# Two deformable convolution layers on eight cores: a shorter first slice, split loads, one matmul for the statistics, and the usual path of a branch placed first

## The chip, the cores and the metric

The kernel runs on the 8 cores of one Trainium2 chip. Each core makes one eighth of the output and talks to no other core. The time is the device time of the slowest core, in microseconds (us). A core has five engines that run their own instruction streams in order and wait for each other by semaphores: TensorE (PE; its weight loads are listed as PEld), VectorE (DVE), ScalarE (ACT), GpSimd (POOL) and SyncE (SP), which issues most of the DMAs.

## The reference

The input x is 2 x 32 x 64 x 64 (images, channels, height, width), all in float32.

```python
def layer0(v):                                   # v = groupnorm(x), one group per channel
    off = conv3x3(v, offset_w) + offset_b        # 4 points x (dx, dy) for each pixel
    attn = softmax(conv3x3(v, weight_w) + weight_b, over the 4 points)
    agg = sum_k attn[k] * bilinear(v, pixel + off[k])
    y = conv1x1(agg, proj_w)
    return gelu(batchnorm(y) * gamma + beta)     # statistics over both images
x = x + layer0(groupnorm(x))
x = x + layer1(groupnorm(x))                     # deformable 3x3 convolution, 9 taps with mask
```

The statistics of the batch norm need all of both images, so every core computes layer 0 for both images and layer 1 for its own quarter of one image.

## The kernel before, in words

**First stage.** A core loads its own image (`raw`, 128 partitions: 32 channels x 4 quarters of the rows), a copy laid out for the 3x3 convolution (`conv_x` to `xc`), the pixels' 5x5 neighbourhoods (`win_x` to `win`, in six loads), and a pack of constants (`early`). VectorE takes the statistics of `raw` in two halves (`statistics`, L1448). TensorE brings the four quarters of each channel together with four matmuls (`combine`, L781; float32 takes two passes, so the trace shows x8). VectorE makes mean and variance of them (`aggregate`, L1156), GpSimd the power -0.5 (`invert`), VectorE the scale and shift (`finish_affine`) and the scaled weights of the convolution (`scale_weights`, `end_weights`, L1330).

**Slices.** The convolution of layer 0 (`convolve0`, L854, then `turn_slice`, L866) is done in five slices, `SLICES`: a quarter of the work each for the last three, an eighth each for the first two. `(n, i0, i1)` is the quarter and the range of its four chunks. From what a slice gives, VectorE and ScalarE make the weights of the 25 neighbours of each pixel in twelve steps (`next_window_weights`, k = 0 to 11; ScalarE's part is `exps0`).

**Windows.** 32 pairs of tiles follow (`for r in range(NPAIR)`). VectorE multiplies the neighbourhoods with the weights (`weigh_windows`, L1413, into one of three `wprod` buffers), TensorE turns and sums them (`sum_windows`, L890, 14 matmuls), ScalarE copies the sums, TensorE folds them (`fold_y`). Slice m's convolution is woven into the pairs by the table `CONV_FROM`, the twelve steps by the table `OPS_AT`: `OPS_AT[r][m]` lists the steps that VectorE issues behind pair r. The statistics of the other image are taken behind pair 2.

**Branch.** If an offset was larger than 2 pixels (`far_flag`), layer 0 is done again by gathers. With the inputs used here it is not. Every engine loads the flag (`is_far`) and jumps over the code of that fallback, which stands between the windows and layer 1.

**Layer 1.** The batch norm's statistics are brought together by `combine(3, ...)` and `aggregate`, the group norm's by `combine(4, ...)`. Convolution, a table of rows written to DRAM, 32 gathers by GpSimd and the weighting follow. A second flag (`is_off`, L375) guards a second fallback, at the end. SyncE waits until the output is stored, loads that flag, and the program ends when all engines have met (L113).

## Time and profile before

| | us |
|---|---|
| median of 3 runs | 220.98 (220.63 to 221.22) |
| the profiled execution: its time | 219.4 |
| its span, first to last instruction of the slowest core (core 2) | 217.5 |
| spans of the other cores | 214.3 to 217.3 |

| engine | busy us | share of the span |
|---|---|---|
| PE | 160.9 | 74% |
| DVE | 138.6 | 64% |
| ACT | 45.2 | 21% |
| POOL | 39.1 | 18% |

The shares are means over stages with different limits: up to 24 us the first loads and the first slice, up to 121 us the windows, up to about 151 us the start of layer 1, and then the gathers. A row of a timeline is one instruction, or several alike (x8), with its start, its duration and, in brackets, how long its engine had been idle and what ended that.

### The profile page before, as it was taken

The page shows a single profiled execution, that of the slowest core. Times are in us where ns is not written, and L with a number is a line of the kernel's source. Part 1 is how long each engine was busy: PE and PEld are TensorE (multiplying, and loading weights), DVE is VectorE, ACT ScalarE, POOL GpSimd, SP SyncE. Part 2 cuts the span into 40 slices and gives each one's busy share as a digit, 9 for nine tenths or more (in the row PEclk, how much of TensorE's full clock was granted, in tenths as well). Part 3 has the DMA queues.
Part 4 walks back from the last instruction along what each step waited for, and adds up shares of the span by engine and source line. Part 5 has one row for each costly group of instructions (what it writes and reads, how often), then busy time and mean ns, then how long its engine had stood idle before and what let it go on. Part 6 is the DMA issues. An engine that isn't in the chain of part 4 may idle for free.

```text
span 217.5 us, 3151 instructions; the slowest of 8 cores (214.3 to 217.5 us)
## 1 busy us (share of the span) xinstructions
PE 160.9 (74%) x1286; PEld 102.9 (47%) x1287; DVE 138.6 (64%) x224; ACT 45.2 (21%) x94; POOL 39.1 (18%) x42
## 2 busy tenths in 40 slices
PE   7375297936999659995999288988679448578652
PEld 2331283634667546684878235773224223334531
DVE  0322999479985998599995166569274757436510
ACT  2004131150116111340211251461204000000100
POOL 2010000300000000000000011000665656356610
PEclk9757589995899999997999979999957995879688
DMA  6999999900000000000000000074111011011100
GB/s 168 243 342 274 311 224 377 291 33 3 0 0 3 0 0 3 5 0 3 0 3 3 9 3 0 3 254 150 51 34 33 29 48 38 26 39 39 44 28 17
DMA packets 6911, 17.03 MB, mean 78 GB/s; under 512 B 930, under 2 KB 3622, under 8 KB 6776
## 3 DMA queue, kind: packets, MB, share of 16 engines
q1 hardware_dynamic: 5720, 14.28, 21.7%
q0 software_dynamic: 1024, 2.10, 3.3%
q10 hardware_dynamic: 144, 0.35, 0.9%
q8 instruction: 14, 0.23, 0.4%
q14 instruction: 9, 0.07, 0.1%
HBM read 14.40 MB, written 2.33 MB: 77 GB/s over the span
## 4 chain that ended last, share of the span: by engine, by line
PE 37%; DVE 19%; issue 15%; POOL 13%; DMA 11%; ACT 2%; POOLq 1%; SPq 1%; DVEq 0%
PE ps_x L890 17%; DVE wprod L1413 8%; POOL got L511 7%; POOL win L511 5%; PE ps_pair L854 5%; DMA win<-table,idx 4%; DMA raw_ahead<-in_x 3%; DMA got<-table,idx 3%; PE ps_pair L781 1%; PE ps_raw L854 1%; PE ps_raw L1043 1%; DVE stats L1448 1%; PE ps_later L749 1%; PE ps_pair L733 1%; DMA table<-xc 1%
## 5 line engine op out<-in xcount | busy, mean ns | idle before, releaser
L890 PE MATMUL ps_x<-early,wprod 128*128 128x128 f32 (+1 forms) x448 | 59.5, 291 | 20.4 <-DVE wprod L1413 19.2
L890 PEld LDWEIGHTS ps_x<-early,wprod 128*128 128x128 f32 (+1 forms) x448 | 51.8, 143 | 31.3 <-DVE wprod L1413 18.7
L1413 DVE TENSOR_TENSOR wprod<-win,wwgt 128x1600 f32<-128x1600 f32 x32 | 57.3, 1819 | 0.1
L505 POOL TENSOR_TENSOR aff<-mv,power 128x1 f32<-128x1 f32 x4 | 3.7, 934 | 126.9 <-DVE mv L1157 126.9
L511 POOL DMA_INDIRECT got<-table,idx x16 | 17.2, 1076 | 28.2 <-DMA table<-xc 19.3
L607 ACT ACTIVATE ysumT<-ps_x 128x512 f32<-128x512 f32 x16 | 9.5, 596 | 56.8 <-PE ps_x L890 56.8
L1027 PE MATMUL ps_x<-early,prod 128*128 128x128 f32 x32 | 6.9, 353 | 16.8 <-DVE prod L1430 16.8
L511 POOL DMA_INDIRECT win<-table,idx x16 | 16.8, 1050 | 12.7 <-DMA win<-table,idx 6.8
L1027 PEld LDWEIGHTS ps_x<-early,prod 128*128 128x128 f32 x32 | 4.4, 171 | 18.5 <-DVE prod L1430 18.5
L854 PE MATMUL ps_pair<-xc,wscaled 112*32 112x512 f32 (+1 forms) x96 | 12.4, 612 | 0.0
L1004 PE MATMUL ps_pair<-win 64*64 64x352 f32 x80 | 10.4, 595 | 1.8 <-DVE vprod L1305 1.1
L1004 PE MATMUL ps_later<-win 64*64 64x352 f32 x80 | 10.0, 577 | 1.3 <-issue 0.6
L1430 DVE TENSOR_TENSOR prod<-win,wgt 128x512 f32<-128x512 f32 x4 | 2.8, 692 | 12.7 <-DMA win<-table,idx 12.7
L1430 DVE TENSOR_TENSOR prod<-got,wgt 128x512 f32<-128x512 f32 x4 | 2.8, 692 | 10.4 <-DMA got<-table,idx 10.4
L1017 PEld LDWEIGHTS ps_x<-early,vprod 128*128 128x128 f32 x48 | 5.8, 154 | 4.7 <-issue 2.7
L1017 PE MATMUL ps_x<-early,vprod 128*128 128x128 f32 x48 | 7.5, 298 | 0.6 <-DVE vlast L1315 0.3
L596 ACT ACTIVATE vprod<-vprod,early 128x128 f32<-128x128 f32 (+1 forms) x25 | 7.8, 462 | 0.3
L655 ACT ACTIVATE xc<-ps_x 128x384 f32<-128x384 f32 x4 | 2.0, 490 | 27.3 <-PE ps_x L1027 27.3
L1448 DVE BATCH_NORM_STATS2 stats<-raw_ahead 128x6 f32<-128x512 f32 x6 | 3.8, 682 | 5.9 <-DMA raw_ahead<-in_x 5.9
L1388 DVE TENSOR_TENSOR vprod<-vprod 128x1600 f32<-128x1600 f32 (+1 forms) x5 | 7.5, 1492 | 0.2
L1305 DVE TENSOR_TENSOR vprod<-ps_pair,rhat 128x704 f32<-128x704 f32 x8 | 7.1, 884 | 0.0
L1305 DVE TENSOR_TENSOR vprod<-ps_later,rhat 128x704 f32<-128x704 f32 x8 | 7.1, 884 | 0.0
(166 smaller groups left out, 193.2 us busy)
## 6 DMA issues: line engine op xcount, KB each, us to landing
win<-in_win_x SPq DMA_DIRECT2D x6, 640.0 KB, 20.8
win<-in_win_x SPq DMA_DIRECT2D x6, 320.0 KB, 18.8
xc<-in_conv_x SPq DMA_DIRECT2D x1, 1848.0 KB, 22.6
table<-xc SPq DMA_DIRECT2D x3, 468.0 KB
later<-in_later SPq DMA_DIRECT2D x2, 582.0 KB, 25.1
xc<-in_conv_x SPq DMA_DIRECT2D x1, 1120.0 KB, 11.4
raw_ahead<-in_x SPq DMA_DIRECT2D x2, 516.0 KB, 11.9
table<-xc SPq DMA_DIRECT2D x1, 702.0 KB
```

The source lines that it names most:

```text
L511: pool.indirect_dma_start(into[t][:, s * P:(s + 1) * P], None, tab, bass.IndirectOffsetOnAxis(ap=idx[:, slot, k:k + 1], axis=0),).then_inc ...
L596: nc.scalar.activation(hat[:, 0:2 * n, s], rel[:, 0:2 * n], ACT.Abs, bias=step[:, SIDE - 1 - s:SIDE - s]).then_inc(hat_abs, 1)
L607: nc.scalar.activation(ysumT[:, c % SUMS, :], sum_bank[c % 2], ACT.Copy).then_inc(ysumT_copied, 1)
L854: last = nc.tensor.matmul(conv_bank[m][32 * j:32 * (j + 1), i0 * P:i1 * P], wscaled[0:XPART, b, dy, :], rows, start=(dy == 0), stop=(dy == 2))
L890: last = nc.tensor.matmul(sum_bank[c % 2][0:m, t * P:(t + 1) * P], wprod[r % WPRODS][:, at + a:at + a + m], idn[:], start=(q == 0), stop=( ...
L1004: nc.tensor.matmul(ps_dense[n % 2][W * r:W * (r + 1), h * GPIX:h * GPIX + WROWS * C], chat[g % 2][W * h:W * (h + 1), pair, slot * P + W * ...
L1017: nc.tensor.matmul(bank[:, P:2 * P], vprod[:, t % 2, r, :], idn[:], start=(r == 0), stop=(r == HALF - 1), is_transpose=True)
L1027: last = nc.tensor.matmul(bank[:, 0:P], prod[:, t % 2, q * P:(q + 1) * P], idn[:], start=(q == 0), stop=(q == CORNERS - 1), is_transpose=True)
L1305: nc.vector.tensor_tensor(dst, ps_dense[pair_number(0, t, pair) % 2][:].rearrange("p (d n) -> p d n", d=2)[:, :, 0:WROWS * C].rearrange("p ...
L1388: made["hats"] = mark(nc.vector.tensor_tensor(square, side[:, N:2 * N, :].unsqueeze(3).broadcast_to([P, N, SIDE, SIDE]), side[:, 0:N, :].u ...
L1413: nc.vector.tensor_tensor(wprod[r % WPRODS].rearrange("p (k n c) -> p k n c", k=PAIR, c=C), taps, wwgt[:, m % 2, w:w + PAIR * WIN].rearran ...
L1448: return nc.vector.bn_stats(stats[:, 2 * b + h, :], raw[:, b, h * GPIX:(h + 1) * GPIX])
```

## The change

- `SLICES` begins with one chunk and three, in place of two and two. TensorE turns slice 0 while slice 1 is under way, and does slice 2 ahead of the first pair instead of at pairs 2 to 4. Slice 0's steps work in the (still unused) `got` buffer, so that slice 1's can overlap them.
- `OPS_AT` issues slice 1's last steps together behind pair 1, slice 2's behind pairs 3 to 6 (before 5 to 7), and those of slices 3 and 4 in three portions, the first one pair later than before.
- The load of `raw` is split into halves, with a semaphore each. `early` is split into `early` and `middle`. `conv_x` is sent with 128 partitions instead of 112, and the second part of its first image ahead of the second pair of window loads.
- For the statistics each partition now makes its own mean and mean of squares (`settle`, two instructions of VectorE), and one matmul with 1/4 on the matching channels averages them over the quarters (`combine`); `aggregate` is a copy and two instructions.
- The flag is turned round (`near_flag`) and loaded at pair 30. The near case is the first block behind the branch and holds layer 1. The `Else` block behind it holds the fallback and a second copy of layer 1.
- SyncE loads the flag of the second fallback before it waits for the output's stores.

```diff
-SLICES = [(0, 0, 2), (0, 2, 4), (1, 0, 4), (2, 0, 4), (3, 0, 4)]
+SLICES = [(0, 0, 1), (0, 1, 4), (1, 0, 4), (2, 0, 4), (3, 0, 4)]
...
-CONV_FROM = {2: 2, 3: 8, 4: 16}
-OPS_AT = {0: {1: range(0, 5)}, 1: {1: range(5, 8)}, 2: {1: range(8, 10)}, 3: {1: range(10, 12)},
+CONV_FROM = {3: 8, 4: 16}
+OPS_AT = {0: {1: range(0, 5)}, 1: {1: range(5, 12)}, 3: {2: range(0, 5)}, 4: {2: range(5, 9)}, 5: {2: range(9, 10)},
...
-            sp.dma_start(raw[:, 0, :], x[0]).then_inc(x_in[0], 16)
+            sp.dma_start(raw[:, 0, 0:GPIX], x[0, :, 0:GPIX]).then_inc(x_half_in, 16)
+            sp.dma_start(raw[:, 0, GPIX:RAWN], x[0, :, GPIX:RAWN]).then_inc(x_in[0], 16)
             load_conv(0)
             load_windows(0)
-            load_windows(1)
             load_conv(1)
             sp.dma_start(raw[:, 1, :], x[1]).then_inc(x_in[1], 16)
+            load_windows(1)
             load_windows(2)
...
+            def settle(count, of=stats):
+
+                nc.vector.bn_aggr(local[:], of[:, 0:count, :]).then_inc(chain[0], 1)
+                at["step"] += 1
+                dve.wait_ge(chain[0], at["step"])
+                nc.vector.scalar_tensor_tensor(out=local[:, 1:2], in0=local[:, 0:1], scalar=local[:, 0:1], in1=local[:, 1:2],
+                                               op0=ALU.mult, op1=ALU.add).then_inc(stats_in, 1)
...
                 pe.wait_ge(stats_in, n)
-                m = 6 * (z - a)
-                for q in range(Q):
-                    last = nc.tensor.matmul(bank[:, q * m:(q + 1) * m], wheel[:, C * q:C * q + P],
-                                            stats[:, a:z, :].rearrange("p j n -> p (j n)"), start=True, stop=True)
-                last.then_inc(stats_mm, 1)
+                nc.tensor.matmul(bank[:, 0:2], share, local[:], start=True, stop=True).then_inc(stats_mm, 1)
...
+            with dve.If(near):
+                layer1()
+            chain[0], at["step"] = dve_step, taken
+            with dve.Else():
+                fallback()
+                layer1()
```

**Places where instructions move.** The first is TensorE's beginning: statistics (L781, now L816), the shifts of the weights (L833, now L866), the slices' convolutions (L854, now L887, into `ps_raw` for slice 0 and `ps_pair` for the rest), the turns (L866, now L899) and the first sum (L890, now L923). Before:

```order
L781 MATMUL ps_pair<-stats,early 128x12 [waits stats_in,early_in]
L781 MATMUL ps_pair<-stats,early 128x12 x3
L833 MATMUL ps_pair<-early,shifts 32x96 [waits shifts_in]
L854 MATMUL ps_raw<-xc,wscaled 32x256 [waits xc_in0,weights_in0]
L854 MATMUL ps_raw<-xc,wscaled 32x256 x11
L854 MATMUL ps_pair<-xc,wscaled 32x256 [waits xc_in0,weights_in0]
L854 MATMUL ps_pair<-xc,wscaled 32x256 x11
L866 MATMUL ps_o<-early,conv_out 128x128 [waits conv_sb]
L866 MATMUL ps_o<-early,conv_out 128x128
L866 MATMUL ps_later<-early,conv_out 128x128 [waits conv_sb]
L866 MATMUL ps_later<-early,conv_out 128x128
L890 MATMUL ps_x<-early,wprod 128x128 [waits win_used]
```

And in the changed kernel:

```order
L816 MATMUL ps_pair<-local,early 128x2 [waits stats_in,early_in]
L866 MATMUL ps_pair<-early,shifts 32x96 [waits shifts_in]
L887 MATMUL ps_raw<-xc,wscaled 32x128 [waits xc_in0,weights_in0]
L887 MATMUL ps_raw<-xc,wscaled 32x128 x11
L887 MATMUL ps_pair<-xc,wscaled 32x384 [waits xc_in0,weights_in0]
L887 MATMUL ps_pair<-xc,wscaled 32x384 x3
L899 MATMUL ps_o<-early,conv_out 128x128 [waits conv_sb]
L887 MATMUL ps_pair<-xc,wscaled 32x384 x8
L899 MATMUL ps_later<-early,conv_out 128x128 [waits conv_sb]
L899 MATMUL ps_later<-early,conv_out 128x128 x2
L887 MATMUL ps_pair<-xc,wscaled 32x512 [waits xc_in1,conv_sb,xc_in0,weights_in0]
L887 MATMUL ps_pair<-xc,wscaled 32x512 x11
L923 MATMUL ps_x<-early,wprod 128x128 [waits win_used]
```

Slice 0's turn moved ahead of two thirds of slice 1, and slice 2's twelve matmuls, with a wait for the second part of `conv_x` (`xc_in1`), stand ahead of the first sum. The second place is VectorE from pair 12 on, where slice 3's steps begin (the reduction into `wsoft` is k = 0, `wprod` is a pair). Before:

```order
L1439 BN_STATS stats<-ps_later 128x6 [waits y_mm]
L1413 TENSOR_TENSOR wprod<-win,wwgt 128x1600 [waits win_summed,win_in2]
L1350 TENSOR_REDUCE wsoft<-ps_later 128x16 [waits conv_mm]
L1352 TENSOR_TENSOR vprod<-ps_later,early 128x128
L1359 TENSOR_TENSOR wshift<-ps_later,wsoft 128x64 [waits dve_step]
L1365 TENSOR_TENSOR vprod<-vprod,early 128x128 [waits dve_step,logit]
L1368 TENSOR_REDUCE far<-vprod 128x1 [waits conv_read]
L1413 TENSOR_TENSOR wprod<-win,wwgt 128x1600 [waits win_summed,win_in2]
L1372 TENSOR_REDUCE wsoft<-wshift 128x16 [waits gate]
L1375 RECIPROCAL wsoft<-wsoft 128x16 [waits dve_step]
L1378 TENSOR_TENSOR vprod<-wshift,wsoft 128x64 [waits dve_step]
L1413 TENSOR_TENSOR wprod<-win,wwgt 128x1600 [waits win_summed,win_in2]
```

And in the changed kernel:

```order
L1503 BN_STATS y_sums<-ps_later 128x6 [waits y_mm]
L1477 TENSOR_TENSOR wprod<-win,wwgt 128x1600 [waits win_summed,win_in2] x2
L1414 TENSOR_REDUCE wsoft<-ps_later 128x16 [waits conv_mm]
L1416 TENSOR_TENSOR vprod<-ps_later,middle 128x128
L1423 TENSOR_TENSOR wshift<-ps_later,wsoft 128x64 [waits dve_step]
L1429 TENSOR_TENSOR vprod<-vprod,middle 128x128 [waits dve_step,logit]
L1432 TENSOR_REDUCE far<-vprod 128x1 [waits conv_read]
L1477 TENSOR_TENSOR wprod<-win,wwgt 128x1600 [waits win_summed,win_in2]
L1436 TENSOR_REDUCE wsoft<-wshift 128x16 [waits gate]
L1439 RECIPROCAL wsoft<-wsoft 128x16 [waits dve_step]
L1442 TENSOR_TENSOR vprod<-wshift,wsoft 128x64 [waits dve_step]
L1448 TENSOR_TENSOR vprod<-vprod 128x320 [waits dve_step,hat_in]
```

One pair more stands ahead of the wait for `conv_mm`, and none any more between k = 9 and k = 11 (before there was one). The third place is VectorE's end of the windows, with the flag, the branch and the first rows behind it. Before:

```order
L1413 TENSOR_TENSOR wprod<-win,wwgt 128x1600 [waits win_summed,win_in5] x4
L370 TENSOR_LOAD far_flag [waits far_known]
L1439 BN_STATS stats<-ps_raw 128x6 [waits y_mm]
L1498 COMPARE_AND_BRANCH
L1503 MEMSET soft 128x4 [waits later_in]
L1202 TENSOR_TENSOR coord<-ps_later,later 128x48 [waits again_conv_mm]
```

And in the changed kernel:

```order
L1477 TENSOR_TENSOR wprod<-win,wwgt 128x1600 [waits win_summed,win_in5] x2
L379 TENSOR_LOAD near_flag [waits far_known]
L1477 TENSOR_TENSOR wprod<-win,wwgt 128x1600 [waits win_summed,win_in5] x2
L1503 BN_STATS y_sums<-ps_raw 128x6 [waits y_mm]
L1722 COMPARE_AND_BRANCH
L1208 BN_AGGR local<-y_sums 128x2 [waits y_stats,later_in]
L1211 SCALAR_TENSOR_TENSOR local<-local 128x1 [waits dve_step]
L1217 COPY mv<-ps_later 128x2 [waits stats_mm]
L1218 SCALAR_TENSOR_TENSOR whole<-mv 128x1 [waits dve_step]
```

The flag's load moved up two pairs, and what stands behind the branch is layer 1's statistics instead of the fallback.

## Rows read from the trace of the kernel before

**Rows 1.** Timeline, 0 to 24 us (start, us, engine, line, operation, [idle before]).

```profile
1.20 0.41 SPq L433 DMA_DIRECT2D xc<-in_conv_x  x1
...
5.14 1.29 SPq L436 DMA_DIRECT2D xc<-in_conv_x  x1
...
7.02 1.29 DVE L1448 BATCH_NORM_STATS2 stats<-raw_ahead 128x6 f32<-128x512 f32 x2 [5.87 <-DMA raw_ahead<-in_x]
8.45 1.78 PE L781 MATMUL ps_pair<-stats,early 128*128 128x12 f32 x8 [3.23 <-DVE stats L1448]
...
12.98 2.79 PE L854 MATMUL ps_raw<-xc,wscaled 112*32 112x256 f32 x24 [0.36 <-DVE wscaled L1330]
...
18.26 0.67 PE L866 MATMUL ps_o<-early,conv_out 128*128 128x128 f32 x2
...
18.96 0.19 DVE L1350 TENSOR_REDUCE wsoft<-ps_o 128x8 f32<-128x32 f32 x1 [5.76 <-PE ps_o L866]
...
23.98 1.82 DVE L1413 TENSOR_TENSOR wprod<-win,wwgt 128x1600 f32<-128x1600 f32 x1
```

**Rows 2.** DMA issues: KB each, median us from issue to landing.

```profile
xc<-in_conv_x SPq DMA_DIRECT2D x1, 1120.0 KB, 11.4
...
xc<-in_conv_x SPq DMA_DIRECT2D x1, 56.0 KB, 17.6
```

**Rows 3.** Timeline of VectorE, 22 to 100 us.

```profile
25.72 0.18 DVE L1350 TENSOR_REDUCE wsoft<-ps_later 128x8 f32<-128x32 f32 x1
...
35.78 1.82 DVE L1413 TENSOR_TENSOR wprod<-win,wwgt 128x1600 f32<-128x1600 f32 x1
38.68 0.38 DVE L1156 BATCH_NORM_AGGREGATE mv<-ps_pair 128x2 f32<-128x48 f32 x1 [1.08 <-PE ps_pair L781]
...
44.88 0.22 DVE L1350 TENSOR_REDUCE wsoft<-ps_later 128x16 f32<-128x64 f32 x1 [3.88 <-PE ps_later L866]
...
67.67 0.22 DVE L1350 TENSOR_REDUCE wsoft<-ps_later 128x16 f32<-128x64 f32 x1 [2.26 <-PE ps_later L866]
...
78.63 7.03 DVE L1413 TENSOR_TENSOR wprod<-win,wwgt 128x1600 f32<-128x1600 f32 x4
```

**Rows 4.** Timeline of all engines, 86 to 130 us.

```profile
86.14 1.75 PE L890 MATMUL ps_x<-early,wprod 128*128 128x128 f32 x14
...
101.99 1.82 DVE L1413 TENSOR_TENSOR wprod<-win,wwgt 128x1600 f32<-128x1600 f32 x1
...
119.25 0.60 ACT L607 ACTIVATE ysumT<-ps_x 128x512 f32<-128x512 f32 x1 [2.96 <-PE ps_x L890]
...
119.97 1.28 ACT L639 ACT_TABLE_LOAD   x1
...
120.47 0.70 DVE L1439 BATCH_NORM_STATS2 stats<-ps_raw 128x6 f32<-128x512 f32 x1 [3.45 <-PE ps_raw L915]
```

**Rows 5.** Timeline of PE and table of stretches, about 49.5 to 56.3 us.

```profile
53.26 3.21 PE L890 MATMUL ps_x<-early,wprod 128*128 128x128 f32 x14 [2.04 <-DVE wprod L1413]
...
49.50:56.30 6.80, 4.75 (x23) 3.77 (x21) 6.60 (x8) 0.00 (x0) 0.00 (x0) 0.50 0.00 0
```

**Rows 6.** The chain that ended last, 115 to 130 us (start, us, what).

```profile
120.55 2.91 issue
123.46 0.06 DVEq L1519
...
123.66 1.06 PE ps_later L781 x8
...
124.74 0.60 DVE mv L1156
```

**Rows 7.** By line: flag loads (L375) and the program's last instructions (L113).

```profile
L375 ACTq TENSOR_LOAD <-off_flag x1: 292/292/292, 213.6 to 213.6; - x1
L375 SPq TENSOR_LOAD <-off_flag x1: 465/465/465, 216.6 to 216.6; - x1
...
L113 SPq DRAIN  x1: 13/13/13, 217.3 to 217.3; - x1
```

More of the change, by code:

```diff
@@ L109, in parts, with build @@
     return views
-def build(nc, x, conv_x, win_x, table_own, table_other, early, later, columns, out):
+def build(nc, x, conv_x, win_x, table_own, table_other, early, middle, later, columns, out):
     with ExitStack() as ctx:
@@ L491, in _ @@
                 store(g)
+            flag = is_off(sp)
             for g in range(NG1):
                 sp.wait_ge(stored[g], 16)
-            with sp.If(is_off(sp)):
+            with sp.If(flag):
                 for g in range(NG1):
@@ L520, in _, with fallback @@
             invert(2, 1)
-            with pool.If(is_far(pool)):
+            near = is_near(pool)
+            def fallback():
                 for n, (b, g) in enumerate(AGAIN):
@@ L623, in _, with fallback @@
                     copy_sums0(r // 2)
-            with act.If(is_far(act)):
+            near = is_near(act)
+            def fallback():
                 for n in range(len(AGAIN)):
@@ L724, in _ @@
+            with act.If(near):
+                layer1()
+            with act.Else():
+                fallback()
+                layer1()
         @block.tensor
@@ L851, in convolve0 @@
                     row = 8 * v + 16 * (j // 2) + j % 2 + dy + 2 * i0
[L852 removed]
+                    at = xc[0:P, b, row * W:row * W + 1]
                     rows = bass.AP(at.tensor, at.offset, [at.ap[0], [2 * W, i1 - i0], [32 * W, 2], [1, W]])
[L854 removed]
+                    last = nc.tensor.matmul(conv_bank[m][32 * j:32 * (j + 1), i0 * P:i1 * P], wscaled[0:P, b, dy, :], rows,
                                             start=(dy == 0), stop=(dy == 2))
@@ L920, in _ @@
             pe.wait_ge(early_in, 16)
-            combine(1, 0, 2, first_stats)
+            combine(1, first_stats)
             turn_shifts(0)
-            for m in range(2):
-                for dy in range(3):
-                    convolve0(m, dy)
-            for m in range(2):
-                turn_slice(m)
+            for dy in range(3):
+                convolve0(0, dy)
+            convolve0(1, 0)
+            turn_slice(0)
+            for dy in range(1, 3):
+                convolve0(1, dy)
+            turn_slice(1)
+            for dy in range(3):
+                convolve0(2, dy)
             for r in range(NPAIR):
+                if r == LOAD_AT:
+                    near = is_near(pe)
                 sum_windows(r)
+                if r == 1:
+                    turn_slice(2)
                 for m, at in CONV_FROM.items():
@@ L1138, in _ @@
+            with pe.If(near):
+                layer1()
+            with pe.Else():
+                fallback()
+                layer1()
         @block.vector
@@ L1446, in statistics @@
             def statistics(b, h):
-                return nc.vector.bn_stats(stats[:, 2 * b + h, :], raw[:, b, h * GPIX:(h + 1) * GPIX])
+                return nc.vector.bn_stats(stats[:, h, :], raw[:, b, h * GPIX:(h + 1) * GPIX])
             def all_statistics(b):
+                if b == 0:
+                    dve.wait_ge(x_half_in, 16)
+                    mark(statistics(0, 0))
                 dve.wait_ge(x_in[b], 16)
-                for h in range(2):
-                    last = statistics(b, h)
-                last.then_inc(stats_in, 1)
+                if b:
+                    mark(statistics(b, 0))
+                link(statistics(b, 1))
+                settle(2)
             nc.vector.memset(idle[:], 0.0).then_inc(idle_zero, 1)
@@ L1522, in _ @@
-            finish_affine(3, 2)
-            def add_layer0(b):
-                for h in range(2):
-                    j = 2 * b + h
-                    dve.wait_ge(gelu, j + 1)
-                    view = raw[:, b, h * GPIX:(h + 1) * GPIX]
-                    nc.vector.tensor_tensor(view, view, yq[:, j, :], ALU.add).then_inc(added, 1)
-                for h in range(2):
-                    dve.wait_ge(added, 2 * b + h + 1)
-                    last = statistics(b, h)
-                last.then_inc(stats_in, 1)
```

807 lines of the change are left out of this document (424 added, 383 removed).

## The prediction

> **What bounds the kernel now.** I read the timeline from the start, then VectorE's idle gaps in the windows, then the chain at the branch, then the end.
>
> The first stage is one line of waits [rows 1]: image, statistics, scaled weights, convolution, turn, VectorE's steps, first pair at 23.98 us. The reader should see that the turn of the first slice (18.26) stands behind the convolution of the second.
>
> From 23.98 to 121 us VectorE sets the pace: a pair costs 7.03/4 = 1.76 us, and I count 1.74 where rows overlap. Its gaps name TensorE each time: 1.08 for the other image's statistics, 3.88 for slice 2, 2.26 for slice 3 [rows 3], and the same 2.26 again for slice 4. At 101.99 the last eight pairs begin; from there TensorE's 14 matmuls a pair, the folds and copies make the end (18.5 us to the last statistics at 120.47) [rows 4]. The change leaves that stretch alone.
>
> At the branch VectorE ends at 120.47 + 0.70 = 121.17, and its next instruction (line 1519) comes at 123.46, though nothing it waits for ends in between: 2.29 us that the chain puts under "issue" [rows 6]. After 151 us the gathers rule, which the change doesn't touch. The program ends with SyncE: flag load at 216.6, last drain at 217.3 [rows 7].
>
> **First stage: -3.4.** The statistics of the image's second half start when it lands and take 1.29/2 = 0.65 less than both; one matmul replaces four (1.78/4 = 0.45, so -1.33); `settle` adds 0.45 (0.25 for the aggregation, a guess below the 0.38 of the four times longer one [rows 3], and 0.2 for a tiny instruction with its wait, no less than the 0.18 of the reduction); `aggregate` grows by 0.1. Together -1.43: the convolution, which waited for its weights until 12.98, could start at 11.55. But it also needs `conv_x`, which lands 11.4 us after its issue at 1.20, at 12.6 [rows 1, 2]. With 128 partitions for 112 it grows by a seventh. Behind the image (7.0) it takes 5.6 us, so +0.8: 13.4. No row shows how the engines share the added rows: the bounds are 12.6 (they travel beside the others) and 14.2 (twice my value, for the split image and the extra issue ahead of it); I take 13.4, by bytes. So the start moves 0.4 later, and the whole gain of the statistics is hidden by this load.
>
> Then the order pays. Slice 0 has half the columns: 2.79/2 = 1.4. A third of slice 1 follows: 2.79 x 1.5/3 = 1.4. One turn for two: 0.35. The copy lies beside the third. 13.4 + 3.15 = 16.55, where the reduction started at 18.96: -2.4. The steps up to the first pair took 5.02. What a chunk costs there: two chunks take 35.78 - 25.72 less three pairs (5.22) and two statistics (1.2) = 3.6; four take 78.63 - 67.67 less three pairs = 5.7 [rows 3]; so 1.05 a chunk, and one chunk less leaves 3.95. First pair at 20.5: -3.4. `middle` adds no wait: it follows `early` on ScalarE's queue and is wanted after 11 us, and both together are what `early` was.
>
> **Windows up to pair 24 (78.0 us before): -6.8.**
> - Slice 2 done early: -3.88. Its cover: it waits for the rest of `conv_x`, now at 5.14 + 17.6 = 22.7 [rows 1, 2], and takes twice slice 0's old 2.79, so it is done by 28.4 even without the load's new place. VectorE asks for it behind pair 3, at 20.5 + 4 pairs (7.0) + slice 1 (4.7) + the other image's statistics (1.2 + 0.45) = 33.9. Queued behind it on TensorE are the first sums, which VectorE needs first for pair 3's buffer, at 32. If that cover went, the 3.9 would come back one for one.
> - The other image's matmul is one instead of four, and its result is read a pair's steps later: -1.08.
> - Slices 3 and 4: one more pair ahead of the wait, so 1.74 of each 2.26 is filled: -3.5. That the pair's buffer is free follows from three buffers: its sum is two back.
> - Slice 1 has a chunk more: +1.05. `settle` and the longer `aggregate`: +0.6.
>
> **Branch and batch norm: -2.7.** From 121.17 to the aggregate at 124.74 it was 3.57, and the aggregate took 0.60 + 0.2. Now: no jump, `settle` 0.45, a matmul of 1.06/4 = 0.27, 0.25 for handing over, and three small instructions, 0.6: with 0.1 for the branch 1.67 for 4.37 [rows 6]. No row shows a branch that is not taken on VectorE; its cost is between 0 and the 2.29 of the taken one. I take 0.1: ScalarE's taken but shorter jump in the same place left no gap (its last copy ends at 119.25 + 0.60, its table load behind the jump starts at 119.97) [rows 4], so the test itself is cheap.
>
> **Group norm ahead of layer 1: -0.3.** The same exchange, 1.06 - 0.27 - 0.45 [rows 6]. **The end: -0.45.** SyncE's flag load of 0.465 leaves the path behind the stores [rows 7].
>
> A rule that speaks against the change stands in the Trainium skill, "Runtime: NRT & Kernel Launch", section "Instruction fetch mechanics": a taken branch out of the fetched window stalls for the fetch of its target. VectorE's 2.29 us agree with it. By that rule each engine now stalls once at the very end, where it leaps over the Else block. What the rows make of such a leap: ScalarE, last of the engines, loads its flag at 213.6 + 0.3, and with a stall of 2.29 is through at 216.2; SyncE, without its own load, is through at about 216.85. So the leap costs nothing, with 0.6 us to spare, and 0 also if there is no stall.
>
> **Sum.** -3.4 - 6.8 + 1.5 - 2.7 - 0.3 - 0.45 = -12.15. The profiled execution took 219.4 (span 217.5); the median of the runs is 220.98, 1.6 more. I take the difference off the median: 208.8.
>
> **Rivals.**
> - *The load binds harder.* `conv_x` lands at 15 or later on the slowest core. For: it is already the last input but one, and the split image adds an issue. Against: bytes alone give 13.4. All of the stage shifts by 1.6 or more: 210.5.
> - *The lower clock bites.* Two or three more stretches like 49.5 to 56.3 fall where VectorE waits for TensorE: +1.5 to +4: 211.5 to 213.
> - *The branch doesn't do what it should.* The untaken branch stalls like the taken one, or the leap at the end comes last: 2.3 back, 211.1. For: on VectorE only a stall is seen. Against: ScalarE's row.
> - *Slower than before.* In the windows TensorE stays at the lower level: each pair's sum costs 1.46 more, and once TensorE is the one waited for, all of it shows. It decides from 12.15/1.46, some nine pairs, on; at twelve pairs beyond my one the time is 208.8 + 17.5 = 226. For: the 6.8 us stretch exists. Against: TensorE now has fewer pauses, and a sum at 86 us took 1.75 behind pauses like these [rows 4].
>
> **How the numbers follow.** My forecast 0.66 (its own range 206.5 to 211: the load's 12.6 to 14.2, the clock's 0 to 2.5); load 0.08; clock 0.13; branch 0.08; slower 0.03; nothing gained in sum, by several small losses, 0.02. The range 205.5 to 213.5 takes in the first four, 205.5 being no cost of the clock, the load at 12.6 and a little of TensorE's last stretch. Within 0.3% (0.7 us) is about what can't be told from no change. Faster 0.95, same 0.02, slower 0.03.
>
> **What would show it.** The first convolution starts on a DMA wait near 13.4, the first pair near 20.5; VectorE's 3.88 and 1.08 are gone and 2.26 is about 0.5; pair 24 is at about 93; under 1.2 us between the last layer-0 statistics and the batch norm's matmul; SyncE ends on its store. Wrong would be a slice 2 whose convolution holds up the first sums past 32 us, a new wait of VectorE for ScalarE in slice 1's steps (all behind one pair now; I count none), or a granted clock of 0.5 over most of 30 to 60 us.

## The result and the profile after

The changed kernel takes 212.3 us (median of 4 runs, 211.53 to 213.28) against 221.04 (220.63 to 221.22): a ratio of 0.961, 95% interval 0.957 to 0.965. It is faster, by 8.7 of the 12.15 us forecast. The time lies in the range 205.5 to 213.5, but above the 206.5 to 211 of the likeliest case. The rival "the lower clock bites" gave this time (211.5 to 213), but by stretches in the windows alone. A loss in layer 1 that neither forecast nor rival had is part of it: with that loss removed (18 warm-up matmuls, below) the time is 210.5. So it lies in the rival's range in part by luck.

Where it went shows a table by stage, in us. The boundaries are the start of the first pair's product on VectorE, the start of the last `y_statistics` (line 1503), the copies of the two combined statistics (`aggregate` for the batch norm, then for the group norm), the issue of the last table store, and the end. The second column takes the slowest core of each profile (core 2 before, core 0 after), the third the mean over eight cores. The last is the mean for the version with all warm-up matmuls, to which the experiments come.

| stage | forecast | slowest core | mean of cores | all warm-ups, mean |
|---|---|---|---|---|
| start to first pair | -3.4 | 23.98 to 20.57: -3.4 | -3.6 | -3.6 |
| to the last statistic | -6.8 + 1.5 | 96.49 to 93.30: -3.2 | -3.6 | -6.4 |
| to the batch norm's aggregate | -2.7 | 4.27 to 1.86: -2.4 | -3.0 | -3.0 |
| to the group norm's aggregate | -0.3 | 6.59 to 6.39: -0.2 | -0.2 | -0.6 |
| to the last table issue | 0 | 17.41 to 21.25: **+3.8** | **+1.3** | 0.0 |
| to the end | -0.45 | 68.76 to 68.13: -0.6 | +1.1 | +0.2 |
| sum | -12.15 | -6.0 | -8.0 | -13.5 |

The slowest cores add up to -6.0 and not to -8.7 because the profiled execution before (219.4) was 1.6 below its median, and the one after (213.28) 1.0 above.

The forecast's step that failed is the clock's: +1.5 in the windows, nothing behind them. It cost 3.1 in the windows and 1.3 in the start of layer 1 (3.8 on the slowest core).

**First stage**, timeline of core 0 (start, duration, operation, idle before), and the load from its issue to its landing:

```profile
13.51 1.50 PE L887 MATMUL ps_raw<-xc,wscaled 128*32 128x128 f32 x24 [0.77 <-DMA xc<-in_conv_x]
16.74 0.18 DVE L1414 TENSOR_REDUCE wsoft<-ps_o 128x4 f32<-128x16 f32 x1 [3.42 <-PE ps_o L899]
20.57 1.82 DVE L1477 TENSOR_TENSOR wprod<-win,wwgt 128x1600 f32<-128x1600 f32 x1
```
```profile
xc<-in_conv_x SPq DMA_DIRECT2D x1, 1280.0 KB, 11.7
```

As forecast the convolution now waits for its load, on all eight cores, and starts at 12.65 to 14.22, 13.32 on the mean core (before 13.60); the first turn is read 2.2 us earlier than in [rows 1] and the first pair comes at 20.57.

**Windows**, VectorE's waits on core 0 that answer to [rows 3], with the last statistic of [rows 4]:

```profile
56.40 0.70 DVE L1503 BATCH_NORM_STATS2 y_sums<-ps_later 128x6 f32<-128x512 f32 x1 [0.89 <-PE ps_later L950]
61.08 0.23 DVE L1414 TENSOR_REDUCE wsoft<-ps_later 128x16 f32<-128x64 f32 x1 [0.52 <-PE ps_later L899]
79.84 0.70 DVE L1503 BATCH_NORM_STATS2 y_sums<-ps_o 128x6 f32<-128x512 f32 x1 [2.31 <-PE ps_o L950]
84.52 0.23 DVE L1414 TENSOR_REDUCE wsoft<-ps_later 128x16 f32<-128x64 f32 x1 [0.52 <-PE ps_later L899]
101.33 0.70 DVE L1503 BATCH_NORM_STATS2 y_sums<-ps_pair 128x6 f32<-128x512 f32 x1 [0.29 <-PE ps_pair L950]
113.87 0.70 DVE L1503 BATCH_NORM_STATS2 y_sums<-ps_raw 128x6 f32<-128x512 f32 x1 [4.42 <-PE ps_raw L950]
```

Between 24 and 112 us these are all: the 3.88 and 1.08 are gone, each 2.26 is 0.52. Behind the 2.31 at 79.84 and part of the 4.42 stands TensorE. The four waits of line 1503, 0.89, 2.31, 0.29 and 4.42, are 3.1 us longer in sum than in the version with all warm-up matmuls below (core 2: 0.69, 0.69, none and 3.45). TensorE's table of stretches (length, busy time of PE, PEld, DVE, ACT and POOL, granted clock, DMA) has the lower level, 0.50 of 2.4 GHz, twice, and its timeline a pause ahead of each:

```profile
74.00:76.00 2.00, 2.00 (x14) 0.92 (x12) 2.00 (x3) 0.00 (x0) 0.00 (x0) 0.50 0.00 0
98.00:100.00 2.00, 2.00 (x11) 1.86 (x10) 2.00 (x2) 0.00 (x0) 0.00 (x0) 0.50 0.00 0
```
```profile
72.47 2.66 PE L923 MATMUL ps_x<-early,wprod 128*128 128x128 f32 x14 [2.89 <-DVE wprod L1477]
95.91 4.91 PE L923 MATMUL ps_x<-early,wprod 128*128 128x128 f32 x28 [2.89 <-DVE wprod L1477]
```

The reader should see the pause of 2.89 in brackets, and behind it a sum of 2.66 where 1.75 is usual [rows 4], and 4.91 for two.

**Branch and start of layer 1.** VectorE's timeline, then TensorE's, then the last three stretches of the table, all of core 0:

```profile
114.67 0.26 DVE L1208 BATCH_NORM_AGGREGATE local<-y_sums 128x2 f32<-128x24 f32 x1
115.73 0.16 DVE L1217 COPY mv<-ps_later 128x2 f32<-128x2 f32 x1 [0.54 <-PE ps_later L816]
```
```profile
115.33 0.35 PE L816 MATMUL ps_later<-local,early 128*128 128x2 f32 x2 [1.61 <-DVE local L1211]
115.55 2.32 PE L777 MATMUL ps_x<-idle 128*128 128x512 bf16 x10
119.89 0.41 PE L821 MATMUL ps_later<-raw_ahead,later 128*128 128x64 f32 x2 [2.02 <-DVE raw_ahead L1605]
...
123.33 2.44 PE L801 MATMUL ps_raw<-raw_ahead,later 128*32 128x330 f32 x20
126.49 1.93 PE L850 MATMUL ps_raw<-xn,later 128*32 128x512 f32 x8 [0.72 <-DVE xn L1629]
```
```profile
115.73:122.12 6.39, 4.11 (x30) 2.12 (x32) 4.00 (x12) 2.93 (x4) 0.55 (x1) 0.90 0.00 1
122.12:143.37 21.25, 19.82 (x176) 12.26 (x176) 12.19 (x36) 6.83 (x13) 0.55 (x1) 0.79 0.28 89
143.37:211.50 68.13, 43.98 (x329) 22.16 (x321) 34.26 (x61) 8.50 (x18) 33.89 (x32) 0.81 0.14 39
```

No jump is left on VectorE: 0.10 between the statistic's end (113.87 + 0.70) and the next instruction, where it was 2.29, within the 2.91 of `issue` [rows 6]. But TensorE's ten warm-up matmuls (line 777) now run at full clock and are done at 117.87; it idles 2.02 to the turn, and the granted clock falls at 120.9 for 10.2 us. The stretch 122.12 to 143.37 keeps TensorE busy for 19.8 of its 21.25 us at a mean clock of 0.79. That is the added 3.8.

Before the change the last of these matmuls ended just ahead of the turn (core 2):

```profile
126.62 2.13 PE L740 MATMUL ps_x<-idle 128*128 128x512 bf16 x6 [0.22 <-issue]
129.08 0.41 PE L788 MATMUL ps_later<-raw_ahead,early 128*128 128x64 f32 x2 [0.33 <-DVE raw_ahead L1530]
```

The place of the fall differs by core. The pause of 1.61 ahead of the combination (line 816) is there on all eight. On cores 3 to 7 the clock falls about 1 us behind its end, and the turn comes after a pause of 0.57 to 0.84. On cores 0 to 2 it doesn't fall there, and falls behind the 2.02.

**The end**, core 0:

```profile
207.67 0.28 ACT L692 ACTIVATE ysumT<-ps_raw 128x128 f32<-128x128 f32 x1 [2.21 <-PE ps_raw L1089]
207.98 0.54 SPq L497 DMA_DIRECT2D out<-ysumT  x1
```

From this copy to the end it is 3.58 us on the mean core, 4.03 before: SyncE's flag load [rows 7] is off the path, and the leap over the Else block costs nothing. On core 0 it takes time: from flag load to drain VectorE, TensorE and GpSimd need 3.5, 3.8 and 3.0 us (core 2 before: 0.6, 0.7 and 0.5; ScalarE 0.8 and 0.7). But the last of them, TensorE, drains at 209.3, ahead of SyncE's 211.2.

### The profile page after: what moved, and what is told of

It reads as the page before. It is cut to its first block, busy times and chain, and to the rows that moved or that the text cites. A ratio compares the mean times of both kernels' runs of the same rounds, so it can differ in the third digit from the quotient of the medians.

```text
span 211.5 us, 3120 instructions; the slowest of 8 cores (206.5 to 211.5 us)
## 1 busy us (share of the span) xinstructions
PE 158.6 (75%) x1263; PEld 100.2 (47%) x1263; DVE 140.5 (66%) x236; ACT 45.3 (21%) x94; POOL 39.0 (18%) x42
## 4 chain that ended last, share of the span: by engine, by line
PE 32%; DVE 26%; DMA 13%; POOL 13%; issue 10%; ACT 2%; SPq 2%; POOLq 1%; DVEq 0%
PE ps_x L923 15%; DVE wprod L1477 12%; POOL got L522 7%; DMA xc<-in_conv_x 6%; POOL win L522 6%; PE ps_pair L887 4%; DMA win<-table,idx 4%; DVE vprod L1452 3%; DMA got<-table,idx 3%; DVE vprod L1457 2%; PE ps_later L786 1%; DMA table<-xc 1%; PE ps_raw L1089 1%; PE ps_raw L1024 1%; DVE stats L1512 1%
## 5 line engine op out<-in xcount | busy, mean ns | idle before, releaser
L923 PE MATMUL ps_x<-early,wprod 128*128 128x128 f32 (+1 forms) x448 | 57.6, 287 | 12.7 <-DVE wprod L1477 12.7
L923 PEld LDWEIGHTS ps_x<-early,wprod 128*128 128x128 f32 (+1 forms) x448 | 51.0, 141 | 22.8 <-issue 11.3
L887 PE MATMUL ps_pair<-xc,wscaled 128*32 128x512 f32 (+1 forms) x96 | 15.5, 752 | 1.2 <-DMA xc<-in_conv_x 1.2
L1050 PE MATMUL ps_later<-win 64*64 64x352 f32 x80 | 11.0, 630 | 1.1 <-DVE vprod L1368 0.5
L1063 PE MATMUL ps_x<-early,vprod 128*128 128x128 f32 x48 | 7.0, 282 | 1.3 <-issue 0.8
L1063 PEld LDWEIGHTS ps_x<-early,vprod 128*128 128x128 f32 x48 | 5.1, 141 | 5.9 <-issue 4.1
L1452 DVE TENSOR_TENSOR vprod<-vprod 128x1600 f32<-128x1600 f32 (+1 forms) x4 | 6.9, 1716 | 0.0
L1375 DVE TENSOR_TENSOR vprod<-vprod 128x640 f32<-128x640 f32 x8 | 6.6, 830 | 0.3
## 6 DMA issues: line engine op xcount, KB each, us to landing
xc<-in_conv_x SPq DMA_DIRECT2D x1, 1280.0 KB, 11.7
```

Source lines behind the costliest of these rows:

```text
L887: last = nc.tensor.matmul(conv_bank[m][32 * j:32 * (j + 1), i0 * P:i1 * P], wscaled[0:P, b, dy, :], rows, start=(dy == 0), stop=(dy == 2))
L923: last = nc.tensor.matmul(sum_bank[c % 2][0:m, t * P:(t + 1) * P], wprod[r % WPRODS][:, at + a:at + a + m], idn[:], start=(q == 0), stop=( ...
L1050: nc.tensor.matmul(ps_dense[n % 2][W * r:W * (r + 1), h * GPIX:h * GPIX + WROWS * C], chat[g % 2][W * h:W * (h + 1), pair, slot * P + W * ...
L1063: nc.tensor.matmul(bank[:, P:2 * P], vprod[:, t % 2, r, :], idn[:], start=(r == 0), stop=(r == HALF - 1), is_transpose=True)
L1375: nc.vector.tensor_tensor(vprod[:, t % 2, 0:half, :], vprod[:, t % 2, 0:half, :], vprod[:, t % 2, HALF:WROWS, :], ALU.add).then_inc(v_adde ...
L1452: made["hats"] = mark(nc.vector.tensor_tensor(square, side[:, N:2 * N, :].unsqueeze(3).broadcast_to([P, N, SIDE, SIDE]), side[:, 0:N, :].u ...
```

## Experiments

Each time stands beside runs of the kernel before on the same chip (medians 220.66 to 220.91), with its ratio to them.

**18 warm-up matmuls.** Theory: what is lost in layer 1 is the clock, behind TensorE's pause. Rival: layer 1's code in its new place is fetched or fed later.

```diff
-WARM = (10, 9)
+WARM = (18, 9)
```

> The change with the warm-up matmuls behind the fourth combination of statistics raised from 10 to 18 (their results are read by nobody). Theory, the clock: in the changed kernel the 10 matmuls run at full clock and end 2.02 us before the turn of the wide copies, TensorE idles there, the granted clock falls to 0.50 at 120.9 and layer 1's region selection and convolution run at it for 10.2 us on the slowest core. Eight more matmuls of about 0.23 us each fill the 2.02 us, so the stretch from the group norm's aggregate to the last table issue, 17.45 to 21.25 us over the eight cores in the changed kernel, goes back to about the 17.4 of the kernel before on most cores, and the time from 212.3 to 209.5 to 210.5. Rival, the place of the code or of other traffic: layer 1's code is reached earlier and is fetched or fed later, whatever TensorE did ahead of it; then the stretch stays at 17.5 to 21.3 and the time at 212.3. If the matmuls end too late the turn is later by up to 0.3 us.

Measured: 210.5 us, 0.956 (0.953 to 0.960). The stretch to the last table issue takes 17.38 to 17.48 on all eight cores. TensorE, core 0:

```profile
112.68 4.04 PE L777 MATMUL ps_x<-idle 128*128 128x512 bf16 x18
117.02 0.41 PE L821 MATMUL ps_later<-raw_ahead,later 128*128 128x64 f32 x2 [0.29 <-DVE raw_ahead L1605]
...
119.63 1.36 PE L801 MATMUL ps_raw<-raw_ahead,later 128*32 128x330 f32 x20
121.71 1.06 PE L850 MATMUL ps_raw<-xn,later 128*32 128x512 f32 x8 [0.72 <-DVE xn L1629]
```

With 0.29 for 2.02 ahead of the turn the same twenty matmuls take 1.36 for 2.44. Nothing else was changed, so the rival falls: the added stretch is the clock.

**And 6 ahead of the combination.**

```diff
+                keep_warm(6, ps_x[0])
                 combine(3, later_stats)
```

> As the run before, with 6 more warm-up matmuls just ahead of the fourth combination of statistics, whose results are read by nobody either: they fill the pause of about 1.6 us between the last window's work and the combination. Theory, the clock: the cores that fall to 0.50 at about 115 (core 4: 115.2 to 125.4) fall because of this pause, so they keep the full clock too, and the stretch from the group norm's aggregate to the last table issue is about 17.4 us on all eight cores: 209 us. If the six matmuls run behind the statistics that they should run beside, the combination is later by up to 0.5 us. Rival, code or traffic: unchanged at 212.3, or more by what the added matmuls delay the combination.

Measured: 209.5 us, 0.949 (0.946 to 0.953). No core falls to the lower level at 113 to 120 any more (three of eight did in the run before); from one aggregate to the next it takes 6.18 to 6.20 on all cores, where it was 6.18 to 6.89. This closes the 1.6 us pause, worth up to 0.7 a core; the two intervals overlap by a hair, so by time alone it is not shown.

**Warm-up matmuls in the windows.**

```diff
+                if r in (16, 24):
+                    keep_warm(12, ps_raw)
                 sum_windows(r)
```

> The change with 12 warm-up matmuls ahead of the sums of the windows 16 and 24, whose results are read by nobody. On the slowest core TensorE's granted clock is 0.50 from 73.1 to 76.5 and from 97.0 to 100.4 in the changed kernel, behind its pauses ahead of these windows, about 1.8 and 1.3 us lost. Theory, the clock: if the pauses are filled the clock stays full, and the start of the last statistic, 113.87 on that core, comes 2 to 3 us earlier: 209.5 to 210.5 us. Rival: the windows are bound by their transfers and by the other engines' copies, TensorE has slack there, or the added 12 matmuls (about 2.8 us at full clock for each place) push the sums later by as much as the clock gave back; then 212.3, up to 213.5 if they push.

Measured: 207.34 us, 0.940 (0.936 to 0.944), a larger gain than expected. From the first pair to the last statistic (length, PE, PEld, DVE, ACT, POOL busy, clock):

```profile
21.16:111.17 90.01, 79.59 (x693) 58.06 (x685) 82.31 (x99) 22.22 (x48) 2.08 (x1) 0.98 0.25 85
```

On the eight cores 89.99 to 90.56 for 91.60 to 94.80. So the windows' true gain is 96.5 - 90.0 = 6.5, and the clock had taken 3.1 of it back. The layer's stretch is still 17.4 to 21.3 here: the two places lose separately. Of the median's gain of 5.0 the windows explain 2.9; in the profile the part behind the tables is shorter too (66.3 for 67.9 on the mean core), for which no run shows a cause.

**Convolution input with 112 partitions.**

```diff
-    conv_x = np.zeros((B, P, XROWS0, W), np.float32)
+    conv_x = np.zeros((B, XPART, XROWS0, W), np.float32)
```

> The change with its convolution input put back from 128 to 112 partitions, as in the kernel before. In the changed kernel the first convolution waits on all eight cores for this input (0.77 to 1.89 us) and starts at 12.65 to 14.22. Theory, bytes: the load is an eighth smaller, its landing up to 0.8 us earlier, and the time about 211.6. Rival: the added partitions travel beside the others, or the start of the transfer and not its size sets the landing; then the convolution starts at the same time and the time stays at 212.3, within 0.3%.

Measured: 211.76 us, 0.960 (0.957 to 0.963), the same as the change.

```profile
xc<-in_conv_x SPq DMA_DIRECT2D x1, 1120.0 KB, 11.6
```
```profile
13.35 1.51 PE L888 MATMUL ps_raw<-xc,wscaled 112*32 112x128 f32 x24 [0.86 <-DMA xc<-in_conv_x]
```

An eighth fewer bytes land after 11.6 instead of 11.7 us, and the convolution starts at 13.40 on the mean core, 13.32 with 128 partitions. By these numbers the added partitions travel beside the others.

**All warm-up matmuls**: the 18, the 6 and the two twelves, and twelve more at pair 2.

```diff
-                if r in (16, 24):
+                if r in (2, 16, 24):
```

> All warm-up matmuls of the runs before together, and 12 more ahead of the sum of pair 2, where TensorE pauses 3.6 us and the granted clock falls to 0.50 from about 30 to 34 or longer on most cores. Theory, the clock: the gains add. The windows' 12 and 12 gave 5.0 us against the changed kernel's median, with the stretch from the group norm's aggregate to the last table issue still at 17.4 to 21.3; the 18 behind the fourth combination put it to 17.4 on all cores. So 207.3 less about 1 to 2 for that stretch, less about 1 for the one ahead of pair 2: 204.5 to 206. Rival: pauses that are filled ahead move the fall to a later place (with the windows filled it shows at 112 to 117 where it didn't before), so that the sum of the stretches at the lower level stays: 207.3.

Measured: 206.36 us (205.91 to 206.76), 0.936 (0.933 to 0.938): the fastest of all, beating both kernels. Core 2, at full clock up to the tables, in the table of stretches:

```profile
21.13:111.15 90.02, 81.45 (x711) 58.55 (x711) 82.32 (x99) 22.20 (x48) 2.08 (x1) 1.00 0.26 85
...
119.13:136.51 17.38, 15.95 (x176) 10.75 (x175) 11.99 (x35) 6.83 (x13) 0.55 (x1) 1.00 0.34 108
```

It lies between the two expectations. The gain over the version with the windows' twelves is 1.0, but the two intervals overlap. The rows have it behind the windows: the stretch to the last table issue takes 17.4 for 18.3 on the mean core, the windows 90.27 for 90.19. So pair 2's twelve give nothing; in the run before, cores at the lower level from 30.6 to 37.6 or from 31.8 to 42.2 took 90.01 too. On core 4 here the clock still falls, from 45.0 to 51.8, and the windows take 91.83.

The table's last column is this version: 13.5 us by the cores' mean, where the forecast without its clock term is 13.65. The kernel before was not run with warm-up matmuls. It loses to the clock too: from the last statistic to the batch norm's aggregate two of its cores take 4.27 and the others, where the lower level sets in at the combination, 4.64 to 5.26. So a part of the 13.5 is its clock's: an estimate, from how far its mean lies above its best cores up to the group norm's aggregate, is 1 us.

**The old branch.** Near jumps again; one statistics matmul, flag load and all else as changed.

```diff
-            with dve.If(near):
-                layer1()
...
-            with dve.Else():
+            with dve.If(near):
                 fallback()
-                layer1()
+            layer1()
```

(the same on the other engines, with the flag's test turned to `is_gt`)

> The change with its branch as in the kernel before: a flag for far, the fallback alone in the If, layer 1 once behind it, so that the near case jumps on every engine. Flag load, settle and the one matmul stay as in the change. Theory of the prediction: the jump costs VectorE 2.29 us, so from the start of the last statistic to the batch norm's aggregate it takes about 4.1 instead of 1.86 us, and nothing is regained at the end (-0.45 there was SyncE's flag load). By that alone 214.6. With the clock's theory: the pause of the jump comes ahead of the warm-up matmuls, the granted clock falls there and is full again when layer 1 selects its region, as in the kernel before, so the stretch to the last table issue goes from 17.45 to 21.25 back to 17.4, 1.3 on the mean core and 3.8 on the slowest: 211 to 213.5, the branch's gain mostly given back. Rival: the jump was free and the four matmuls cost it: 1.9 us stay, and 212.3.

Measured: 211.77 us, 0.961 (0.958 to 0.964): no difference from the change. VectorE, then TensorE, core 0:

```profile
115.56 0.26 DVE L1202 BATCH_NORM_AGGREGATE local<-y_sums 128x2 f32<-128x24 f32 x1 [2.27 <-issue]
```
```profile
117.02 4.05 PE L773 MATMUL ps_x<-idle 128*128 128x512 bf16 x9 [0.24 <-issue]
120.98 0.66 PE L817 MATMUL ps_later<-raw_ahead,later 128*128 128x64 f32 x2
```

Last statistic to aggregate: 4.24 us on the mean core for 1.86, so the jump is worth 2.38 there. But the warm-up matmuls then run at the lower level (nine in 4.05), which fills the time to the turn with no pause, and the clock is full again behind them: the stretch to the tables takes 17.55 for 18.74. What the jump costs the pause gives back, above all on the slowest core (18.08 at most, for 21.25). So in this kernel the branch edit alone gained nothing in time.

The Trainium skill, "Runtime: NRT & Kernel Launch", section "Instruction fetch mechanics", says that a taken branch out of the fetched window stalls its engine. The 2.27 under issue here agree, as do the 0.10 in the change, where the branch is not taken.

**The old branch with all warm-ups**, the same edit there.

> The version with all warm-up matmuls (206.4 us), with the branch as in the kernel before: the fallback alone in the If, layer 1 once behind it. With the granted clock at its upper level throughout there is nothing for the jump's pause to give back. Theory: the jump costs the 2.38 us that it cost between the last statistic and the aggregate in the changed kernel (4.24 for 1.86), and the time is 208.7. Rival: the jump's time is regained behind it by something other than the clock (in the run with the old branch alone the stretch behind the tables was 1.0 shorter too), and the time is 206.4 to 207.2.

Measured: 211.83 us, 0.961 (0.955 to 0.967): 5.5 slower, more than either expectation. TensorE, then VectorE, core 5:

```profile
112.96 2.74 PE L773 MATMUL ps_x<-idle 128*128 128x512 bf16 x6 [2.96 <-issue]
115.49 0.39 PE L812 MATMUL ps_later<-local,early 128*128 128x2 f32 x2
```
```profile
115.92 0.16 DVE L1214 COPY mv<-ps_later 128x2 f32<-128x2 f32 x1 [2.39 <-PE ps_later L812]
```

The jump's pause lets the clock fall, and the six matmuls ahead of the combination, 2.74 for 1.47 us, now stand behind the jump and in front of the combination: VectorE waits 2.39 for 0.47. So 4.27 more between statistic and aggregate on the mean core: 2.38 the jump, the rest those six. The jump's price is real and not regained, but this run doesn't measure it alone.

**The old chunks.** The first image in slices of two and two chunks, with the old order of convolutions, turns and copies, slice 0's steps back in the shared buffer, and slice 1's over pairs 0 to 2.

```diff
-SLICES = [(0, 0, 1), (0, 1, 4), (1, 0, 4), (2, 0, 4), (3, 0, 4)]
+SLICES = [(0, 0, 2), (0, 2, 4), (1, 0, 4), (2, 0, 4), (3, 0, 4)]
```

> The change with the first image's slices cut as before (two chunks and two chunks instead of one and three), both convolved ahead of the first turn, and the steps of slice 1 over pairs 0 to 2. Loads, the one matmul for the statistics and slice 2's early place stay as in the change. Theory of the prediction: the gain of the first stage is the order alone, the statistics' gain being hidden by the convolution's load, so the first pair comes at 13.4 + 11 = 24.4 instead of 20.4 us (mean of the cores), and the time is 216. Rival: the earlier statistics and single matmul brought it; then the first pair stays below 22 and the time at 212.3 to 213.

Measured: 213.74 us, 0.971 (0.967 to 0.976). Core 0:

```profile
12.48 2.79 PE L885 MATMUL ps_raw<-xc,wscaled 128*32 128x256 f32 x24 [1.46 <-DMA xc<-in_conv_x]
...
22.56 1.82 DVE L1474 TENSOR_TENSOR wprod<-win,wwgt 128x1600 f32<-128x1600 f32 x1
```

From the convolution's start to the first pair 10.30 us on the mean core, as before the change (10.40), for 7.06: chunks and order together are worth 3.2. The convolution still waits for its load on seven of eight cores, so the statistics bring none of it. The time lies between the two expectations: it rises by 1.4 only, since the windows take 90.51 for 93.10: partly the smaller slice 1, partly fewer stretches at the lower level (none at 72 us on six of eight cores). To part them:

**The old chunks with all warm-ups.**

> The version with all warm-up matmuls (206.4 us), with the first image's slices of two and two chunks and the old order of the first stage. Theory of the prediction: the first pair comes 3.25 us later after the convolution's start, and slice 1, a chunk smaller, gives 1.05 back in the windows: 90.0 becomes 89.0 and the time is 208.6. Rival: the windows are bound from the other end, by TensorE's sums or the transfers, and give the later start back whole: then 87 in the windows and 206.4 to 207.

Measured: 209.17 us, 0.947 (0.942 to 0.952), 2.8 slower. First pair at 23.63 for 20.39; windows 88.66 to 88.69 on six cores for 90.0, so slice 1's third chunk costs 1.3 (forecast 1.05). 3.2 less 1.3 leaves 1.9 for the 2.8 measured; on the slowest core, which sets the time, the clock was down from 48 to 55 and the windows took 90.6. The theory's 208.6 was near, and its rival, the later start given back whole, falls.

**Slice 2 at its old place.**

```diff
-CONV_FROM = {3: 8, 4: 16}
+CONV_FROM = {2: 2, 3: 8, 4: 16}
```

(its steps behind pairs 5 to 7)

> The change with slice 2 convolved and turned where it stood before, between the sums of pairs 2 to 5, its copy by ScalarE at pair 4 and its steps on VectorE behind pairs 5 to 7. All else as in the change. Theory of the prediction: VectorE waits 3.9 us for slice 2 again, and the time is 216.2. Rival: TensorE, freed of 2.8 us ahead of the first sums, and VectorE, held up by slice 1's larger steps, meet elsewhere, the wait is short or hidden: 212.3 to 213.5.

Measured: 218.08 us, 0.989 (0.985 to 0.993): 5.8 slower, outside both expectations. The same with all warm-ups:

> The version with all warm-up matmuls (206.4 us), with slice 2 convolved and turned at its old place between the sums of pairs 2 to 5. Theory of the prediction: its 3.88 us come back and nothing else, the windows take 93.9 and the time is 210.3. Rival, found in the run with slice 2 late: the convolution also stands ahead of the other image's combined statistics on TensorE, and VectorE waits for these too (2.28 us there where the clock was partly at the lower level, 1.08 in the kernel before), so 95 to 96.2 in the windows and 211.4 to 212.6. Second rival: the steps of slice 2 lie over fewer pairs and wait less: under 93, 209.

Measured: 212.87 us, 0.963 (0.958 to 0.969), and 95.55 to 95.94 us in the windows on seven cores for 90.0. VectorE, core 5:

```profile
37.21 0.16 DVE L1213 COPY mv<-ps_pair 128x2 f32<-128x2 f32 x1 [1.41 <-PE ps_pair L813]
43.41 0.23 DVE L1410 TENSOR_REDUCE wsoft<-ps_later 128x16 f32<-128x64 f32 x1 [3.84 <-PE ps_later L896]
```

The 3.88 come back as 3.84, and with them a wait of 1.41 for the other image's statistics, though one matmul makes them: it queues behind slice 2's convolution. The first rival expected this, and 212.6 us at most.

This pair of versions also speaks to what a wait covers. With slice 2 late, core 4 is at the lower level for 10 us from 45.2 on (the sums of pairs 5 and 6), and its windows take 95.61, where cores with 3.4 us of it take 95.55 to 95.58. With slice 2 early (all warm-up matmuls), core 4 is there from 45.0 to 51.8 (pairs 6 to 8), and its windows take 91.83 for 90.0. A sum of each on TensorE, and VectorE's next wait for a statistic (0.69 without the lower level), first late, then early:

```profile
51.31 3.25 PE L920 MATMUL ps_x<-early,wprod 128*128 128x128 f32 x14 [1.09 <-DVE wprod L1473]
61.09 0.70 DVE L1499 BATCH_NORM_STATS2 y_sums<-ps_later 128x6 f32<-128x512 f32 x1 [0.76 <-PE ps_later L947]
```
```profile
47.16 3.25 PE L923 MATMUL ps_x<-early,wprod 128*128 128x128 f32 x14 [0.54 <-DVE wprod L1480]
57.12 0.70 DVE L1506 BATCH_NORM_STATS2 y_sums<-ps_later 128x6 f32<-128x512 f32 x1 [2.10 <-PE ps_later L950]
```

**Steps of slices 3 and 4 one pair earlier.**

```diff
-OPS_AT.update({CONV_FROM[m] + 5 + k: {m: ops} for m in (3, 4)
-               for k, ops in enumerate((range(0, 5), range(5, 9), range(9, 12)))})
+OPS_AT.update({CONV_FROM[m] + 4 + k: {m: ops} for m in (3, 4)
+               for k, ops in enumerate((range(0, 5), range(5, 8), range(8, 10), range(10, 12)))})
```

> The version with all warm-up matmuls (206.4 us), with the steps of slices 3 and 4 on VectorE one pair earlier and over four pairs, as in the kernel before. Theory of the prediction: VectorE waits 2.26 instead of 0.52 us for each of the two turns, 1.74 twice, so the stretch from the first pair to the last statistic is 93.5 instead of 90.0 us and the time 209.9. Rival: TensorE's last stretch or the other images' statistics take up part of the wait: 206.4 to 208.

Measured: 214.01 us, 0.971 (0.966 to 0.978): 7.7 slower, 3.5 expected. VectorE's waits on core 5:

```profile
59.53 0.22 DVE L1417 TENSOR_REDUCE wsoft<-ps_later 128x16 f32<-128x64 f32 x1 [2.26 <-PE ps_later L899]
76.92 1.83 DVE L1480 TENSOR_TENSOR wprod<-win,wwgt 128x1600 f32<-128x1600 f32 x1 [1.15 <-PE ps_x L923]
80.85 0.70 DVE L1506 BATCH_NORM_STATS2 y_sums<-ps_o 128x6 f32<-128x512 f32 x1 [2.10 <-PE ps_o L950]
85.53 0.23 DVE L1417 TENSOR_REDUCE wsoft<-ps_later 128x16 f32<-128x64 f32 x1 [2.26 <-PE ps_later L899]
115.83 0.70 DVE L1506 BATCH_NORM_STATS2 y_sums<-ps_raw 128x6 f32<-128x512 f32 x1 [4.32 <-PE ps_raw L950]
```

2.26 for 0.52, twice, is the forecast term. The other 2.7 (96.47 for 90.27 in the windows, less 3.5) are new waits for TensorE. Its clock is at the lower level around 70 to 75 or 95 to 100 on seven of eight cores although the twelve matmuls stand there. Core 6 has no such stretch and takes 95.09, most others 96.6: the clock has 1.5 of it. In this order TensorE's pause (2.19) lies ahead of the sum before, and the twelve matmuls, 2.54 us on core 6 behind an idle of 0.16, fill no pause but stand between two sums. So this run doesn't part the moved steps from those warm-ups, whose places were chosen for the other order.

## Why the prediction was right, and where it was not

- **First stage, -3.4:** measured -3.4 and -3.6. Chunks and order are all but 0.3 of it, as said, and the statistics' gain is hidden by the load. Its start at 13.4 came true (13.32 on the mean core) by luck: the seventh of bytes added to the load costs nothing. The forecast started from core 2, where the load before landed at 12.56; over the cores it landed at 11.7 to 14.2 before, and lands at 12.5 to 14.1 now.
- **Windows, -6.8:** 6.5 where the clock holds. Slice 2's 3.88 and the two 1.74 show in the rows. The 1.08 was booked on the single matmul and its later reading. With the single matmul in place and slice 2 late it came back as 1.41, so it belongs to slice 2's move, which also puts slice 2's steps ahead of the reading. Slice 1 cost 1.3 instead of 1.05.
- **TensorE's clock, +1.5 (0 to 4): the failed step.** It took 3.1 in the windows, within the term's bounds but twice its size, and it looked no further than pair 24: for the start of layer 1 the forecast had 0, and it took 1.3 on the mean core, 3.8 on the slowest. The pauses forecast at the slices' steps came (2.89 twice), at two places that VectorE had no slack for. In the kernel before, the windows took 96.49 or 96.50 on seven cores, with one stretch at the lower level or several; the eighth, with two more at 58 and 79, took 98.21. So most of these stretches were covered by slack. For the place at 45 to 57 us core 4 of the two versions above speaks for slice 2's wait as the cover. For the two places at 72 and 96 us, which took the 3.1, that the removed waits had covered them is argued and not shown.
- **Branch, -2.7:** -2.4 at its place on the slowest core, -3.0 on the mean, with an untaken branch at 0.1 as said. What was missed is behind it: the ten warm-up matmuls were long enough only because the jump's pause had slowed them. In the kernel before they ran slowly up to the turn; now they end early, by 2.02 us on three cores. On the other five the fall comes behind the 1.61 ahead of the combination. The saving at the branch turned into a lower clock in layer 1, and the old branch gives the same time.
- **Group norm -0.3, end -0.45:** measured -0.2, and -0.45 from the last copy to the end.
- The gathers' part changed by +1.1 on the mean core and -0.6 on the slowest. With the same code behind the tables it took 66.3 to 67.9 on the mean core over the profiles of the versions here, so one profile can't tell a difference of this size. It stays open.

## What to carry to other kernels

Before a wait is removed, ask what it covered. On TensorE that is its own pauses: seven to ten microseconds at the lower clock cost next to nothing behind VectorE's wait for slice 2, and seven cost 1.8 us with the wait gone. Warm-up matmuls are sized for the pause that they bridge at the clock at which they run; when the work around them moves, look at the gap behind them and at the granted clock of the next stretch, and count them anew. Test an edit in a version that holds the clock, or its gain may show as nothing.
